# Layer-1 and layer-2 skip rows and queries moved into the edge streams; first finish and second keys and values joined in one stage

## What was changed

In `opening` the part with skip rows and queries is taken out. Its loads are those of values and keys alone, the bias goes to 3 partitions instead of 128, and some of its tiles (x among them, as `x_t`) are laid into `acc`, which is now allocated ahead of it. `conv_stream` makes skip rows and queries itself, between its first preparations and its first slot, in memory that `lent` uses later and with PSUM that the queries use later. Scaling and the We columns are done once, on weights and bias, so that one product gives all 260 columns and a group needs four operations; VectorE writes the parts straight into `qsplit`. In the first stream `acc` is cleared in two pieces, since x lies in the first 6272 columns. `conv_finish` of layer 1 and `conv_project` are replaced by `finish_and_keys`, which finishes group by group and transposes, multiplies, copies out and stores values and keys beside it, with the loop of the opening. Here is the core; where the opening loses lines, the lines that go are those named above (300, 409 to 417, 481, 512).

```diff
# opening
-                        for n, k in enumerate(("v", "k", "s", "q")):
+                        for n, k in enumerate("vk"):
...
+                            sp.dma_start(b_rows[:, n * D:(n + 1) * D],
+                                         a[f"L0_gnn_b{k}1"].partition_broadcast(3)).then_inc(b_in.sem, 16)
...
-                            if g == NG - 2:
-                                sp.wait_ge(stored.sem, 16 * STORES)
-                                sp.dma_start(last_of, last_row[:, 0:SP // 2]).then_inc(last_in.sem, 16)
+                        sp.wait_ge(stored.sem, 16 * STORES)
+                        sp.dma_start(last_of, last_row[:, 0:SP // 2]).then_inc(last_in.sem, 16)
# finish_and_keys (new): SyncE, with near = 2 groups
+                        sp.dma_start(x[:, 0:near], skip_rows[:, 0:near]).then_inc(skip_in[0].sem, 16)
...
+                        sp.dma_start(x[:, near:NW * D], skip_rows[:, near:NW * D]).then_inc(skip_in[1].sem, 16)
+                        sp.dma_start(agg_rows.rearrange("p (w c) -> p w c", w=NW), acc3[:, :, ACCW:total]).then_inc(stored.sem, 16)
+                        for lo in range(0, NW, KV_AT_ONCE):
+                            n, h = min(KV_AT_ONCE, NW - lo), lo // KV_AT_ONCE % 2
+                            sp.wait_ge(evacuated.sem, evacuated.at(lo + n))
+                            sp.dma_start(kv_rows[:, lo:lo + n, :], kv4[:, h, 0:n, :]).then_inc(kv_stored[h].sem, 16)
# VectorE: three operations on the sums of weights, group 0, eight on the bias, groups 1 to 6
+                            link(dve.tensor_tensor(part, part, over(rec3), ALU.mult))
...
+                            link(dve.tensor_tensor(to, to, acc3[:, ws, 0:D], ALU.add))
+                            link(dve.tensor_tensor(part, over(pe3), we_b[:, :].rearrange("p (h c) -> p h c", h=H).unsqueeze(1)
+                                                   .to_broadcast([P, G, H, C]), ALU.mult))
+                            dve.tensor_tensor(to, to, acc3[:, ws, 0:D], ALU.add).then_inc(finished.sem, 1)
# TensorE
+                        def turn_x(t):
+                            pe.wait_ge(finished.sem, finished.at(min((t + 1) * TURN - 1, NW - 1) // G + 1))
...
+                        turn_x(0)
...
+                        for n in range(NW):
+                            if n % TURN == 0:
+                                pe.wait_ge(xt_ready.sem, xt_ready.at(n // TURN + 1))
+                                if n // TURN + 1 < TURNS:
+                                    turn_x(n // TURN + 1)
+                            if n >= PLACES:
+                                pe.wait_ge(evacuated.sem, evacuated.at(n - PLACES + 1))
+                            pe.matmul(place_in(n), x[:, n * P:(n + 1) * P], w_all[:, :], start=True, stop=False)
+                            pe.matmul(place_in(n), ones_b[:, :], b_parts[:, :], start=False, stop=True).then_inc(made.sem, 1)
# conv_stream: SyncE
                         sp.dma_start(idx_all[:, :], a["src_tiles"]).then_inc(idx_in.sem, 16)
+                        for n, k in enumerate("sq"):
+                            to = slice(n * D, (n + 1) * D)
+                            sp.dma_start(wb3[:, 0, to], a[f"L0_gnn_W{k}{layer}"]).then_inc(sq_in.sem, 16)
+                            sp.dma_start(wb3[:, 1, to], a[f"L0_gnn_b{k}{layer}"].partition_broadcast(P)).then_inc(sq_in.sem, 16)
+                        sp.dma_start(we_b, a[f"L0_gnn_We{layer}"][0, :].partition_broadcast(P)).then_inc(sq_in.sem, 16)
                         fetch_dl(0)
...
                             fetch_edges(0, first=True)
+                        for g in range(NG):
+                            for (lo, hi), sig in zip(HALVES, skip_stored):
+                                sp.wait_ge(sq_added.sem, sq_added.at(g * G + hi))
+                                sp.dma_start(skip_of[:, g * G + lo:g * G + hi, :], sq3[:, lo:hi, 0:D]).then_inc(sig.sem, 16)
                         slots(sp, slot)
# ScalarE
                         take(0, 0)
+                        act_e.wait_ge(sq_split.sem, sq_split.at(NG))
+                        for sig in skip_stored:
+                            act_e.wait_ge(sig.sem, sig.at(16 * NG))
                         slots(act_e, slot)
# TensorE
+                        pe.wait_ge(sq_prepared.sem, sq_prepared.at(3))
+                        for n in range(NW):
+                            if n >= SQ_PLACES:
+                                pe.wait_ge(sq_added.sem, sq_added.at(n - SQ_PLACES + 1))
+                            pe.matmul(sq_place(n), x_t[:, n * P:(n + 1) * P], wb3[:, 0, :], start=True, stop=True).then_inc(sq_made.sem, 1)
+                        pe.wait_ge(sq_split.sem, sq_split.at(NG))
                         slots(pe, slot)
# VectorE
-                        dve.memset(acc[:, :], 0.0).then_inc(cleared.sem, 1)
-                        dve.wait_ge(cleared.sem, cleared.at(1))
+                        dve.memset(acc[:, over_x:NW * total], 0.0).then_inc(cleared.sem, 1)
                         expand(0, 0)
...
+                        for g in range(NG):
+                            for j in range(G):
+                                n = g * G + j
+                                if j in starts and g:
+                                    sig = skip_stored[starts.index(j)]
+                                    dve.wait_ge(sig.sem, sig.at(16 * g))
+                                dve.wait_ge(sq_made.sem, sq_made.at(n + 1))
+                                dve.tensor_tensor(sq3[:, j, :], sq_place(n), wb3[:, 1, :], ALU.add).then_inc(sq_added.sem, 1)
+                            dve.wait_ge(sq_added.sem, sq_added.at((g + 1) * G))
...
+                            sq_link(dve.tensor_copy(of_part(0), q))
+                            sq_link(dve.tensor_tensor(rest3, q, of_part(0), ALU.subtract))
+                            sq_link(dve.tensor_copy(of_part(1), rest3))
+                            sq_link(dve.tensor_tensor(of_part(2), rest3, of_part(1), ALU.subtract))
+                            dve.sem_inc(sq_split.sem, 1)
+                        if over_x:
+                            dve.memset(acc[:, 0:over_x], 0.0).then_inc(cleared.sem, 1)
```

More of the change, by code:

```diff
@@ L219, in opening @@
                 ps_e = ps_y
[L220 to L221 removed]
+                b_in, project_in, b_made, made, evacuated, last_in = (
+                    signal("op_" + n) for n in ("b_in", "loaded", "b_made", "made", "evacuated", "last_in"))
                 kv_stored = (signal("op_kv_stored0"), signal("op_kv_stored1"))
[L223 to L225 removed]
                 x_turned, xt_ready = signal("op_x_turned"), signal("op_xt_ready")
[L227 removed]
+                PLACES, N_LOADS, EARLY, TURN = 4, 3, 8, 4
                 TURNS = -(-NW // TURN)
@@ L475, in _ @@
                             last_mm.then_inc(turned.sem, 1)
-                        pe.wait_ge(copied.sem, len(to_turn))
-                        for n in range(NW):
-                            if n >= PLACES:
-                                pe.wait_ge(added.sem, added.at(n - PLACES + 1))
-                            pe.matmul(place_in(n), x_t[:, n * P:(n + 1) * P], w_all[:, 2 * D:4 * D], start=True, stop=True)\
-                              .then_inc(made.sem, 1)
                         pe.wait_ge(counted.sem, TC + 1)
@@ L508, in _ @@
                                        ps_e[:, at:at + SP].rearrange("e (b p) -> e b p", b=SB)).then_inc(copied.sem, 1)
-                        for g in range(NG):
-                            act_e.wait_ge(results.sem, results.at(g + 1))
-                            act_e.copy(q3[:, g * G:(g + 1) * G, :, :],
-                                       parts[:, :].rearrange("p (k g c) -> p g k c", k=3, g=G)).then_inc(kept.sem, 1)
                     @block.gpsimd
@@ new lines, in finish_and_keys @@
+                ps_x = pb(done, "ps_x", [P, 512])
+                ps_y = pb(done, "ps_y", [P, 2 * 1024])
+                chained, we_in, stored, finished = signal("cf_chain"), signal("cf_loaded"), signal("cf_stored"), signal("cf_finished")
+                skip_in = (signal("cf_skip_in0"), signal("cf_skip_in1"))
+                w_in, b_in, b_made, x_turned, xt_ready, made, evacuated = (
+                    signal("op_" + n) for n in ("loaded", "b_in", "b_made", "x_turned", "xt_ready", "made", "evacuated"))
@@ L716, in conv_stream @@
+                stage_end(cf_chain=finish_and_keys.linked, cf_loaded=16)
+        def conv_stream(qsplit, acc, x_t, layer, with_edges):
             total = ACCW + (D if with_edges else 0)
@@ L751, in conv_stream @@
                 issuing = signal("issuing")
+                sq_in, sq_made, sq_added, sq_chain, sq_split = (
+                    signal("np_" + n) for n in ("loaded", "made", "added", "chain", "results"))
+                sq_prepared = signal("cs_prepared")
+                skip_stored = (signal("np_stored0"), signal("np_stored1"))
+                SQW = D + QW
+                SQ_LINKS, SQ_PLACES = 4, 4
```

(2 more changed lines are left out.)

230 lines of the change are left out of this document (127 added, 103 removed).

## What the kernel has to compute

```python
q = (x @ Wq + bq).reshape(n, H, C)                       # H = 4 heads of C = 32
k = (x @ Wk + bk).reshape(n, H, C); v = (x @ Wv + bv).reshape(n, H, C)
e = (ea @ We).reshape(-1, H, C)                          # ea: one weight an edge
alpha = jnp.einsum('ehc,ehc->eh', q[dst], k[src] + e) / jnp.sqrt(C)
w = softmax of alpha over the edges of each target node
out = segment_sum((v[src] + e) * w, dst) + x @ Ws + bs   # "skip rows": x @ Ws + bs
```

## Baseline

| | us |
|---|---|
| median of three runs | 6979.37 (6979.01 to 6992.54) |
| the profiled execution | 6976.4 |
| its span, first to last instruction | 6974.6 |
| opening | 0 to 183 |
| first stream | 183 to 1533 |
| finish and projection | 1533 to 1689 |
| second stream | 1689 to 3011 |

### Profiler output for the unedited kernel

The page is one execution under the profiler, slowest core; times in us unless marked ns, Lnnn a source line. Parts: engine busy times, 40 slices in busy tenths (PEclk is TensorE's granted clock), DMA queues, the critical chain, the costliest instruction groups (busy, mean ns, idle before and its releaser), DMA issues. The chain is left out here.

```text
span 6974.6 us, 101652 instructions
## 1 busy us (share of the span) xinstructions
PE 3372.9 (48%) x20244; PEld 2691.1 (39%) x20246; DVE 3693.6 (53%) x8446; ACT 2149.6 (31%) x5684; POOL 3628.9 (52%) x3958
## 2 busy tenths in 40 slices
PE   5476666754556555535677703332233352233322
PEld 3466556652445445424333303232232232232222
DVE  6566666666555556557777789432232322232333
ACT  2455555532555555533444408300000010000001
POOL 0555555532555555501566605166666636666664
PEclk8677887776666666657898855656655675665665
DMA  4454445543333333311211100211111121111111
GB/s 143 135 151 147 149 148 152 153 136 98 105 108 108 109 107 109 109 57 35 69 59 58 48 5 0 85 43 44 45 45 45 44 90 53 43 45 45 45 45 50
DMA packets 371343, 569.67 MB, mean 82 GB/s; under 512 B 87034, under 2 KB 247948, under 8 KB 370700
## 3 DMA queue, kind: packets, MB, share of 16 engines
q0 software_dynamic: 140272, 311.94, 15.6%
q1 hardware_dynamic: 230940, 256.45, 11.1%
HBM read 509.24 MB, written 58.86 MB: 81 GB/s over the span
## 5 line engine op out<-in xcount | busy, mean ns | idle before, releaser
L826 POOL DMA_INDIRECT ring<-kv_table,idx x1568 | 1503.4, 959 | 1075.7 <-DMA ring<-kv_table,idx 652.5
L2164 POOL DMA_INDIRECT rows_in<-rel_table,idx x1568 | 1485.7, 948 | 799.7 <-DMA rows_in<-rel_table,idx 408.3
L1343 PE MATMUL ps_s<-rows_in,onehot 128*128 x3520 | 720.7, 390 | 1629.8 <-SPq L2180 1390.2
L1343 PEld LDWEIGHTS ps_s<-rows_in,onehot 128*128 128x128 f32 x3520 | 674.7, 295 | 1675.9 <-issue 1674.6
L1370 DVE TENSOR_TENSOR acc<-acc,ps_s 128x128 f32 x880 | 250.0, 284 | 1454.6 <-PE ps_s L1343 1437.2
L959 PE MATMUL ps_s<-pv,lent 128*128 128x136 f32 x3520 | 826.5, 389 | 106.8 <-DVE acc L1018 106.3
L959 PEld LDWEIGHTS ps_s<-pv,lent 128*128 128x128 f32 x3520 | 711.4, 282 | 144.5 <-DVE acc L1018 132.9
L1352 DVE TENSOR_SCALAR onehot<-iota_row,dloc_e,ewn_e 128x128 f32<-128x128 f32 x1772 | 548.6, 358 | 196.8 <-issue 176.5
L1035 DVE TENSOR_TENSOR key<-ps_q,key 128x528 f32<-128x528 f32 x440 | 306.6, 706 | 644.3 <-ACT pv L915 367.6
L914 ACT COPY key<-ring 128x256 f32 x880 | 352.7, 401 | 753.9 <-PE ps_s L959 382.0
L1797 POOL DMA_INDIRECT from_src<-score_table,idx x432 | 424.3, 982 | 236.1 <-issue 111.2
(11 more groups left out here) (340 smaller groups left out, 4971.1 us busy)
## 6 DMA issues: line engine op xcount, KB each, us to landing
dl_row<-dloc_slots SPq DMA_DIRECT2D x132, 640.0 KB, 3.9
eb<-in_edge_attr SPq DMA_DIRECT2D x440, 128.0 KB
ring<-kv_table,idx POOLq DMA_INDIRECT x1568
rows_in<-rel_table,idx POOLq DMA_INDIRECT x1568, 2.5
flags<-flag_rows SPq DMA_DIRECT2D x88, 168.0 KB
rel_table<-y_out SPq DMA_DIRECT2D x14, 1024.0 KB, 4.3
lo_row<-lo_rows SPq DMA_DIRECT2D x44, 256.0 KB, 4.1
rel_table<-y_out SPq DMA_DIRECT2D x14, 768.0 KB, 3.6
```

The lines of the kernel that those rows point to most:

```text
L826: pool.indirect_dma_start(ring3[:, s % (2 * RING), :], None, kv_table, bass.IndirectOffsetOnAxis(ap=idx[:, s:s + 1], axis=0))\
L1343: last_mm = pe.matmul(to, one(n, j), ring_rows(places[m], j), start=(j == 0), stop=(j == 1))
L2164: pool.indirect_dma_start(rows3[:, t, :], None, table, bass.IndirectOffsetOnAxis(ap=idx[:, t:t + 1], axis=0))\
```

## Forecast, written ahead of the run

Gathers were taken to pace each stream, with none beside the work before it. Opening -66.8, streams +26 and +24, between them -82 gave -98.8: 6877.6 us profiled, 6880 for the median, range 6858 to 6922.

## Measured

The kernel now needs 1.5% less time.

The changed kernel takes 6880.14 us, the median of four executions (6864.42 to 6886.72). The kernel before, with one more execution, takes 6979.19. The ratio is 0.9849, its 95% interval 0.9835 to 0.9862 (that of the two medians is 0.9858): faster by 1.38 to 1.65%. The forecast was 6880 us, with a range from 6858 to 6922. The medians agree to a tenth of a microsecond, the terms do not, and the study is about them.

A forecast was written before the change was run, and what follows sets the result against it.

The forecast's parts named there:

- Opening: Before the first stream: projections and groups leave, SyncE's stores end it, the stream starts at 116.1 instead of 182.90, -66.8 us.
- The groups in a stream: At each stream's start: seven groups make skip rows and queries, 8.0 us each, all split at T+72 and T+71.
- The wait of GpSimd: At a stream's twelfth group, tile 44: the full ring makes GpSimd wait for ScalarE, +26 us and +24 us.
- From there to a stream's end: After tile 44: gathers pace the stream again, so the +26 and +24 us stay; ScalarE makes good another 18 us.
- Between the streams: Finish of layer 1 with keys beside it: TensorE sets the end, second stream starts at 1607, -82 us.
- The range of 6863 to 6898: The forecast's own range for the total in us, with the share of TensorE's clock between the streams.
- The second rival: Between the streams: keys stay at the lower clock because TensorE is held up too often, 27 us more, 6907; chance 0.08.
- Behind the second stream: All stages after the second stream, where the code is the same: no difference forecast, 0 us.
- Streams that stay behind by 44 and 43 us: First rival, in the streams: ScalarE and TensorE never make their lag good, 6917 us; chance 0.12.
- A ring that never fills: Third rival, at the streams' starts: ring is freed before it fills, rows and queries hidden whole, -149, 6831 us; chance 0.04.
- Gathers at a stand beside VectorE: Fourth rival, at the streams' starts: gathers stop beside VectorE's new work, streams late by 72 and 71 us, 6974; chance 0.03.
- A clock that stays low in the first stream: Fifth rival: TensorE doesn't climb to its higher clock in the first stream, 208 us more, 7088; chance 0.03.

The follow-up runs named there:

- the kernel before with a late tile 44: Kernel before, with GpSimd waiting ahead of tile 44's gather in both streams until VectorE has added and rescaled the first chunk: 7045.82 us, time up 0.32%.
- the narrow additions: The changed kernel's own bias additions in the streams, one window at a time, where another run added to four and three at once; changed kernel 6880.14 us.
- the short split: Changed kernel with three of the four operations that split the queries left out in the streams, products taking the first part three times: 6868.36 us.

## Review

### Why the prediction was right, and which of its steps were not

**Opening** (-66.8, measured -69.8). SyncE ends it, as said. TensorE began 2.5 us sooner (22.27 against 24.74 in the earlier trace rows), where 1.6 were counted, between bounds of nothing and 3. SyncE's last load took 1.7 us (111.38 to 113.10), where the 2.3 had no row behind it. What the forecast didn't say is that the opening has a risk of its own: in two of the ten profiles with the new opening TensorE kept the slower pace, in one for all windows and in one for all but the last few, and the stage took 133.8 and 128.6 us. (The record of the clock begins only at 114 and 97 us there, so the pace is told.) The old keys loop can be slow too: in the kernel before with a late tile 44 four windows took 6.64 us up to 65 us, where it was 3.7 from 44 us on in the earlier trace rows; the old opening took 184.7 us then, where it has otherwise 179.9 and 182.9.

**The groups in a stream** (8.0 us each, done at T+72 and T+71; measured 7.96 and 7.49 on average, T+69.3 and T+67.3). The first group was split at T+21.6 and T+22.4, where T+24.2 was taken, and that is most of what the first stream had too much. In a group the second cast was wrong, which took 1.12 us and not the 0.64 that it has in the opening; the groups of the second stream were half a us shorter than allowed all the same.

**The wait of GpSimd** (+26 and +24; measured +24.2 and +18.3 at tile 44). The mechanism is shown: the wait stands there, and is gone when the split is short. The second stream's term was mis-sized by 6 us: the split was done 3.7 us sooner, and from it to the second chunk's first copy it took 23.9 us, where 26.8 were taken.

**From there to a stream's end** (all of it stays). This step was too hard on the streams. At the end +20.5 and +9.0 were left. The second stream, steady to 0.1 us in two profiles of the old kernel, shows it best: six profiles with the narrow additions have tile 44 at T+93.3 on average, 18.5 us later than before, and are 13.5 us longer (1335.0 against 1321.5). Three of the six have no profile of the old kernel beside them; the other three are 9.0, 10.3 and 13.2 us longer for 17.6 to 18.3. So half to three quarters stay. Where the rest is won back, the runs don't settle; in the changed kernel's second stream GpSimd's gathers are 18.3 us behind those of before at tile 48, 15.2 at tile 500 and 10.2 at the last one.

**Between the streams** (-82, measured -66.6). The failed step is "from 1550 I take 11 windows at the lower clock (in the opening it lasted from 24.74 to 44, 19 us) and 38 at the higher". TensorE's start at 17.4 us was right (17.6), the eight bias operations took 3.0 us (3.1), and the bounds from all-high (-91) to all-low (-55) held: with products ahead of the loop the stage took 65.7 and 65.9 us, some 90 less than before. But 19 us was one draw: from TensorE's start to the rise of its clock the seven profiles have 10 to 55. (The range of 6863 to 6898 that the sum gives for the clock doesn't follow from its own bounds, which make it 6871 to 6907.) The second rival had the direction right (27 us more; 15.4 came), not the cause. The Trainium skill (TensorE: Matmul & The Clock Gate, A second HAM failure mode: psum-queue depth-cycling) lets the clock fall because TensorE idles between groups that cycle through PSUM. Here it was busy 5.00 of every 5 us from 20 to 70 us into the stage, at the lower clock, by a profile that models the ends of products, and with the same four places it kept the higher one for all 49 windows once it had been busy before them. The trace does not bear that rule out for this loop.

**Behind the second stream** (nothing). Right as far as the profiles can tell: 13.6 us in the first pair, but the old tail's own three differ by 29.

**The other rivals.** Streams that stay behind by 44 and 43 us: they stay behind by 20.5 and 9.0, and ScalarE's shorter waits for gathers show how. A ring that never fills: it took the short split to see that, and 20 to 28 us in all. Gathers at a stand beside VectorE: they lost 4 us, at the first two groups. A clock that stays low in the first stream: 0.79 granted, as before.

So the range was right for a mixed reason, and the agreement to a tenth of a microsecond was luck. The mechanisms were those forecast, and the profiled execution, forecast at 6877.6 us, took 6883.1; but a stage between the streams put 15.4 us too short, streams put 20.5 us too long, an opening 3 us better and a tail that happened to be 13.6 us longer cancelled to that. With the tail left out the profiled execution gained 106.9 us, 8 more than forecast.

### What to carry to other kernels

A stage that moves beside a bottleneck is free only until a buffer between the two fills: find the buffer, count how much of it is left when the new work ends, and charge the greater part of the wait there. A loop that TensorE enters out of a long wait had no single duration in these runs: price it at both clocks, look at more than one profile, and if the wait is there anyway, fill all of it with products that nobody reads. A total that agrees proves none of its terms.

### What had not been expected of the hardware

TensorE, busy without a gap, stayed at the lower clock (0.50 granted) for anything from 10 to 55 us of one loop between the streams, whose instructions were the same, and in the opening at the slower pace once for all 49 windows and once for all but the last few. Where the waits ahead of a loop were filled with products to the end, in two kernels between the streams and in one in the opening, the loop ran at the higher pace throughout.

Gathers do meet operations of VectorE. From the timeline of the changed kernel, GpSimd and VectorE, in the first stream and, at 1593, in the second; the last two rows are of the kernel with the short split, second stream:

```profile
162.66 1.69 POOL L882 DMA_INDIRECT ring<-kv_table,idx  x1 [0.30 <-issue]
...
170.70 1.66 POOL L882 DMA_INDIRECT ring<-kv_table,idx  x1 [0.30 <-DMA ring<-kv_table,idx]
...
162.40 1.12 DVE L1199 TENSOR_TENSOR lent<-lent,qsplit 128x924 f32<-128x924 f32 x1
...
170.41 1.12 DVE L1199 TENSOR_TENSOR lent<-lent,qsplit 128x924 f32<-128x924 f32 x1
...
1593.71 0.94 POOL L882 DMA_INDIRECT ring<-kv_table,idx  x1 [2.16 <-issue]
...
1593.42 1.12 DVE L1200 CAST qsplit<-lent 128x924 bf16<-128x924 f32 x1
...
1603.33 1.33 POOL L882 DMA_INDIRECT ring<-kv_table,idx  x1 [0.30 <-issue]
...
1603.27 0.71 DVE L1198 CAST qsplit<-lent 128x924 bf16<-128x924 f32 x1
```

A gather that starts early in a subtraction ends 0.83 us after that subtraction does (162.40 + 1.12 + 0.83 = 164.35, as 162.66 + 1.69; 170.41 + 1.12 + 0.83 = 172.36, as 170.70 + 1.66) and takes 1.7 us instead of 0.95. One that has started just before it, as those at 164.65 and 172.66, keeps its 0.94. Five of the first 44 gathers of the stream took over 1.2 us so, and one where the subtractions were left out. The first cast of a group holds a gather as well: the one at 1603.33 ends 0.68 us after the cast does. The second cast, though longer, does not: the gather at 1593.71 starts 0.29 us into one and takes 0.94 us. The Trainium skill (SBUF — State Buffer, Who interferes with whom) says that an operation of VectorE with two inputs in SBUF contends with a GpSimd instruction that reads SBUF. By these rows a gather counts as one, since it waits for the end of the subtraction; the prediction had read the rule the other way. The first cast has one input, which that sentence doesn't cover. All this cost nothing in the end here: the gathers are 2.1 us behind at tile 32 (T+61.9 with the subtractions, T+59.8 without), but reach tile 40 at T+74.2 and T+74.1, and then have the ring to wait for.

The second cast of a group took 1.12 us, the first 0.71, both 128x924 from f32 to bf16. Moving the source changed nothing. What differs by the code is the shape: the first reads and writes seven rows with gaps, the second reads one unbroken row and writes seven. The Trainium skill (VectorE: DVE Perf Modes, What auto-detection actually checks) grants an operation with one source, both ends in SBUF, the mode of two results a cycle where the outermost dimensions of source and destination are both even or equal. By that rule the second cast, 924 in one and 7 in the other, gets none, and a scratch with a gap between its rows would. That wasn't tried.
